# Attention and routing with the next decay made behind the scores, sums copied first, norms fused on VectorE, scores on 64-row tiles

### What does this kernel compute?

```
q = layernorm(x);  k = v = ctx
ifg = concat(q, k, v);  ig = ifg @ igate_w.T + igate_b;  fg = ifg @ fgate_w.T + fgate_b
cs = cumsum(log_sigmoid(fg));  log_D = tril(cs[:, None] - cs[None, :]) + ig[None, :]
m = max(log_D, -1);  D = exp(log_D - m)
C = (qh @ kh.T) / sqrt(32) * D
h = (C / (max(|sum C|, exp(-m)) + 1e-6)) @ vh
x = x + layernorm(h) * ln_scale
xf = layernorm(x).reshape(2048, 256)
logits = xf @ Wr + br;  top 2, softmax of the two
each expert takes its first 512 tokens in order (rank by cumulative count)
out = gelu(xg @ W1 + b1) @ W2 + b2;  final = sum of gate * out
return x + final
```

### Which lines change?

- Order: `log_decay` and its exponential for the next unit are issued behind the present unit's scores. The lags of the later stages shrink: x1 and its statistics at 3 (was 3 and 4), the second norm at 4 (was 5), transposes at 4 and router at 5 (was 7), ranking, slots and scatter at 6 (was 9, or 10 at the end). The transposed rows go to `ps_r` instead of `ps_t`. A batch's scatter is issued in two halves.
- Sums: the first half's sums are copied out by ScalarE (was VectorE); the second half's by VectorE as before.
- Norms: the heads' product is one instruction over both halves; VectorE takes the mean away and multiplies by `ln_scale` in one instruction, and multiplies by the deviation and adds x in another (was GpSimd, two). The second norm is a scale and bias on ScalarE (was VectorE). The factor 1/sqrt(32) is put into the queries.
- Scores: the block-diagonal queries are 2 blocks wide, not 4, written in 2 instructions with a mask of scales; each product takes 64 rows of the array and 256 columns, two such products for one of 128 rows and 512 columns. `cmat` holds the heads in another order, `place(h)`.
- The first expert's weight splits go ahead of the loop, apart from the low part of three pieces. `scores(0)` goes behind the transposes of the maxima.

In short (`slots_of` and `routing` are otherwise the code that stood in the loop):

```diff
+        def place(h):
+
+            k, j = divmod(h, HPC)
+            return ((j // 2) * 4 + k * 2 + j % 2) * P
...
-            nc.gpsimd.memset(q_diag[:, :, :, :, :], 0.0)
...
+            def scatter(b, halves):
+                pool.wait_ge(placed, b + 1)
...
+                for i in halves:
+                    for k in range(2):
+                        c = 2 * i + k
+                        nc.gpsimd.indirect_dma_start(
+                            slots, bass.IndirectOffsetOnAxis(ap=slot_i[:, b % 2, c:c + 1], axis=0),
+                            row[:, b % ROWS, i, :], None, bounds_check=E * CAP - 1, oob_is_err=False,
+                        ).then_inc(rows_out[b % 2], 16)
...
-            for step in range(STEPS + 1):
...
+                if (b := batch_at(step, 3)) is not None:
+                    pool.wait_ge(x1_stats, b + 1)
+                    if b >= 1:
+                        pool.wait_ge(row_ready, b)
+                    link(nc.gpsimd.tensor_scalar(rs_1[:, :], mv_1[:, :, 1], LN_EPS, None, ALU.add))
+                    link(nc.gpsimd.tensor_tensor(rs_1[:, :], rs_1[:, :], eps_half[:, 0:2], ALU.pow))
+                    for i in range(2):
+                        last = nc.gpsimd.tensor_scalar(nb_1[:, i:i + 1], mv_1[:, i, 0:1], rs_1[:, i:i + 1], -1.0, ALU.mult, ALU.mult)
+                    last.then_inc(x1_rstd, 1)
+                if step == UNITS + 1:
+                    scatter(5, [1])
+                if (b := batch_at(step, 6)) is not None:
+                    scatter(b, [0])
...
-                if (b := batch_at(step, 3)) is not None:
...
-                    link(nc.gpsimd.tensor_tensor(hh, hh, lns[:, :].unsqueeze(1).broadcast_to([P, 2, D]), ALU.mult))
-                    x1 = x_all[:, 2 * b:2 * b + 2, :]
-                    nc.gpsimd.tensor_tensor(x1, hh, x1, ALU.add).then_inc(x1_ready, 1)
...
-                b = batch_at(step, 9) if step < UNITS + 1 else batch_at(step, 10)
-                if b is not None:
-                    pool.wait_ge(placed, b + 1)
-                    if b == 0:
...
+                if (b := batch_at(step, 6)) is not None and b != 5:
+                    scatter(b, [1])
...
-                for j in range(HPC):
-                    last = nc.scalar.activation(q_diag[DH * j:DH * (j + 1), u % 2, :, j, :],
-                                                xcT[DH * j:DH * (j + 1), u, 0:KC, :], ACT.Copy)
-                    last.then_inc(q_ready, 1)
+                for a in range(2):
+                    last = nc.scalar.activation(q_diag[:, u % 2, :, a, :], xcT[:, u, 0:KC, :], ACT.Identity,
+                                                scale=q_side[:, a:a + 1])
+                last.then_inc(q_ready, 1)
...
+            first_high(range(3))
             act.wait_ge(a_turned, 1)
...
             diag_queries(1)
+            first_high(range(3, 5))
...
             nc.scalar.activation(kfac[:, :], kfac[:, :], ACT.Exp).then_inc(factors_ready, 1)
-
...
+            decay_exp(0)
+            for step in range(STEPS):
+                if (b := batch_at(step, 5)) is not None:
                     act.wait_ge(row_turned, b + 1)
                     if b >= 1:
                         act.wait_ge(router_done, b)
...
+                if (b := batch_at(step, 4)) is not None:
+                    act.wait_ge(x1_rstd, b + 1)
+                    if b >= ROWS:
+                        act.wait_ge(rows_out[(b - ROWS) % 2], 64 * ((b - ROWS) // 2 + 1))
+                    for i in range(2):
+                        last = nc.scalar.activation(row[:, b % ROWS, i, 0:D], x_all[:, 2 * b + i, :], ACT.Identity,
+                                                    bias=nb_1[:, i:i + 1], scale=rs_1[:, i:i + 1])
+                    last.then_inc(row_ready, 1)
...
+                if (b := batch_at(step, 6)) is not None and b <= 5:
+                    pair_exp(b)
+                if step + 1 < UNITS:
+                    decay_exp(step + 1)
...
+                            ACT.Copy, scale=SCALE).then_inc(state_ready, 1)
+                if (b := batch_at(step, 1)) is not None:
+                    act.wait_ge(o_done, 2 * b + 1)
...
+                    nc.scalar.activation(o_sb[:, 0, :].rearrange("p (h n) -> p h n", h=NH), turned_sums, ACT.Copy
+                                         ).then_inc(o_taken[0], 1)
...
+            first_low(range(2))
...
+            first_low(range(2, 5))
+
+            def slots_of(b):
+                dve.wait_ge(ranked, b + 1)
...
+                if b >= 2:
+                    dve.wait_ge(rows_out[b % 2], 64 * (b // 2))
...
+            def routing(b):
+                dve.wait_ge(router_done, b + 1)
+                if b >= 2:
+                    dve.wait_ge(gexp_ready, b - 1)
+                    dve.wait_ge(placed, b - 1)
...
+            def earlier_keys(b):
+
+                if b == 0:
+                    dve.wait_ge(factors_ready, 1)
+                    link(nc.vector.tensor_scalar(floor_n[:, :, :], floor_n[:, :, :], NORM_EPS, None, ALU.add))
+                dve.wait_ge(f_done, b + 1)
...
+            def heads_joined(b):
+
+                hh = h_sb[:, b % 2, :, :]
+                dve.wait_ge(f_taken, b + 1)
+                dve.wait_ge(o_done, 2 * b + 2)
+                nc.vector.tensor_tensor(o_sb[:, 1, :].rearrange("p (h n) -> p h n", h=NH), turned_sums,
+                                        f_sb[:, :].rearrange("p (h n) -> p h n", h=NH), ALU.add).then_inc(o_taken[1], 1)
+                dve.wait_ge(o_taken[0], b + 1)
+                dve.wait_ge(o_taken[1], b + 1)
+                osb = o_sb[:, :, :].rearrange("p i (h n) -> p (i h) n", h=NH)
+                dn = den[:, :, :].rearrange("p i h -> p (i h)")
+                link(nc.vector.scalar_tensor_tensor(out=dn, in0=osb[:, :, DH], scalar=-1.0, in1=osb[:, :, DH],
+                                                    op0=ALU.mult, op1=ALU.max))
+                link(nc.vector.scalar_tensor_tensor(out=den[:, :, :], in0=den[:, :, :], scalar=NORM_EPS,
+                                                    in1=floor_n[:, :, b * NH:(b + 1) * NH], op0=ALU.add, op1=ALU.max))
+                link(nc.vector.reciprocal(den[:, :, :], den[:, :, :]))
+                link(nc.vector.tensor_tensor(hh.rearrange("p i (h d) -> p (i h) d", h=NH), osb[:, :, 0:DH],
+                                             dn.unsqueeze(2).broadcast_to([P, 2 * NH, DH]), ALU.mult))
...
+                dve.wait_ge(h_stats, b + 1)
+                for i in range(2):
+                    last = nc.vector.scalar_tensor_tensor(out=hh[:, i, :], in0=hh[:, i, :], scalar=mv_h[:, i, 0:1],
+                                                          in1=lns[:, :], op0=ALU.subtract, op1=ALU.mult)
+                link(last)
+
+            def x1_of(b):
+
+                dve.wait_ge(h_rstd, b + 1)
+                for i in range(2):
+                    x1 = x_all[:, 2 * b + i, :]
+                    last = nc.vector.scalar_tensor_tensor(out=x1, in0=h_sb[:, b % 2, i, :], scalar=rs_h[:, i:i + 1], in1=x1,
...
+                last.then_inc(x1_ready, 1)
+                dve.wait_ge(x1_ready, b + 1)
+                for i in range(2):
+                    last = nc.vector.bn_stats(stat_1[:, i, :], x_all[:, 2 * b + i, :])
...
+                if b >= 1:
+                    dve.wait_ge(x1_rstd, b)
+                for i in range(2):
+                    last = nc.vector.bn_aggr(mv_1[:, i, :], stat_1[:, i, :])
+                last.then_inc(x1_stats, 1)
+
+            for step in range(STEPS):
...
+                    earlier_keys(b)
+                if (b := batch_at(step, 6)) is not None:
+                    slots_of(b)
+                if (b := batch_at(step, 2)) is not None:
+                    heads_joined(b)
...
+                    x1_of(b)
...
+                    routing(b)
+                if step < 3:
+                    first_low([5 + step])
...
-                pe.wait_ge(q_ready, HPC * (u + 1))
+                pe.wait_ge(q_ready, u + 1)
                 if u >= 1:
                     pe.wait_ge(c_ready, u)
                 for k in range(KC):
-                    last = mm(ps_s[:, k * 512:(k + 1) * 512], xcT[:, u, KC + k, :],
-                              q_diag[:, u % 2, k, :, :].rearrange("p j s -> p (j s)"), start=True, stop=True)
+                    for g in range(2):
+                        half = slice(64 * g, 64 * (g + 1))
+                        at = g * 512 + k * 2 * P
+                        last = mm(ps_s[:, at:at + 2 * P], xcT[half, u, KC + k, :],
+                                  q_diag[half, u % 2, k, :, :].rearrange("p j s -> p (j s)"), start=True, stop=True,
+                                  skip_group_check=True)
                 last.then_inc(s_done, 1)
...
-            scores(0)
...
             last.then_inc(m_turned, 1)
+            scores(0)
...
+                for n, h in enumerate(sorted(range(NH), key=place)):
                     r, q = divmod(b * NH + h, BH // 4)
```

(70 more changed lines are left out.)

224 lines of the change are left out of this document (79 added, 145 removed).

### What did one profiled run look like?

The page is one execution under the profiler, slowest core; times in us unless marked ns, Lnnn a source line. Parts: engine busy times, 40 slices in busy tenths (PEclk is TensorE's granted clock), DMA queues, the critical chain, the costliest instruction groups (busy, mean ns, idle before and its releaser), DMA issues.

```text
span 398.2 us, 6255 instructions
## 1 busy us (share of the span) xinstructions
PE 322.0 (81%) x2097; PEld 259.2 (65%) x2097; DVE 243.9 (61%) x648; ACT 199.9 (50%) x381; POOL 217.1 (55%) x273
## 2 busy tenths in 40 slices
PE   0798398988889883330599999999999999999970
PEld 0665264555646562220389999899999999998870
DVE  7641436789999997760157655676665666666410
ACT  1354258766575530000266666566666566665700
POOL 5260601445456684577056258486575947665670
PEclk9997579999999995555589999999999999999995
DMA  6930290000021212441744455346444553100120
GB/s 200 356 101 2 95 339 16 28 26 28 1 81 41 69 54 78 142 157 45 227 142 121 158 147 173 116 136 191 134 159 122 173 165 101 48 20 2 46 68 13
DMA packets 34248, 43.00 MB, mean 108 GB/s; under 512 B 4354, under 2 KB 27600, under 8 KB 34088
## 3 DMA queue, kind: packets, MB, share of 16 engines
q1 hardware_dynamic: 28648, 32.84, 27.0%
q0 software_dynamic: 4608, 9.53, 7.2%
q10 hardware_dynamic: 960, 0.23, 0.3%
HBM read 30.71 MB, written 14.81 MB: 114 GB/s over the span
## 4 chain that ended last, share of the span: by engine, by line
PE 61%; issue 9%; ACT 8%; DVE 8%; POOL 6%; DMA 5%; SPq 1%; POOLq 0%; ACTq 0%; DVEq 0%
PE ps_s L1058 23%; PE ps_a L1075 10%; PE ps_f L1075 5%; PE ps_o L1075 5%; POOL slots L431 4%; ACT q_diag L493 4%; DMA x_all<-in_x_dram 3%; PE ps_s L892 2%; PE ps_x L969 2%; DVE row L732 2%; PE ps_x L1037 2%; PE ps_a L1089 1%; ACT oT_sb L541 1%; PE ps_a L942 1%; PE ps_a L945 1%
## 5 line engine op out<-in xcount | busy, mean ns | idle before, releaser
L827 DVE TENSOR_TENSOR w_lo<-w_raw,w_hi 128x512 fp32r<-128x512 f32 x56 | 43.1, 769 | 59.3 <-ACT w_hi L578 59.3
L572 ACT ACTIVATE g_f<-ps_s,b_cols 128x512 f32<-128x512 f32 x64 | 44.1, 689 | 62.5 <-PE ps_s L1058 62.3
L457 POOL DMA_INDIRECT acc<-out_dram,token x32 | 36.2, 1132 | 32.0 <-DMA out_dram<-res,token 21.6
L1058 PE MATMUL ps_s<-x_hi,w_hi 128*128 128x512 f32 x128 | 52.3, 409 | 0.7 <-DVE x_lo L791 0.7
L834 DVE TENSOR_TENSOR g_lo<-g_f,g_hi 128x512 fp32r<-128x512 f32 x64 | 49.2, 768 | 5.2 <-ACT g_hi L582 5.2
L1058 PE MATMUL ps_s<-x_hi,w_lo 128*128 128x512 f32 x128 | 51.4, 402 | 0.0
L1058 PE MATMUL ps_s<-x_lo,w_hi 128*128 128x512 f32 x128 | 51.4, 402 | 0.0
L467 POOL DMA_INDIRECT out_dram<-res,token x32 | 33.7, 1053 | 31.4 <-DVE res L818 24.3
L431 POOL DMA_INDIRECT slots<-row,slot_i x32 | 31.9, 998 | 21.3 <-DVE row L778 13.2
L582 ACT ACTIVATE g_hi<-g_f 128x512 fp32r<-128x512 f32 x64 | 39.8, 622 | 0.3
L578 ACT ACTIVATE w_hi<-w_raw 128x512 fp32r<-128x512 f32 x56 | 34.8, 621 | 0.0
(11 more groups left out here) (214 smaller groups left out, 785.8 us busy)
## 6 DMA issues: line engine op xcount, KB each, us to landing
w_raw<-in_L_ffn_W_dram SPq DMA_DIRECT2D x64, 256.0 KB, 3.0
slots<-pad_row SPq DMA_DIRECT2D x1, 4160.0 KB, 14.9
xg<-slots SPq DMA_DIRECT2D x7, 520.0 KB, 3.9
x_all<-in_x_dram SPq DMA_DIRECT2D x4, 512.0 KB, 9.4
c_all<-in_ctx_dram SPq DMA_DIRECT2D x4, 512.0 KB, 9.7
out_dram<-x_all SPq DMA_DIRECT2D x8, 256.0 KB, 2.1
b_b<-in_L_ffn_b_dram SPq DMA_DIRECT2D x1, 1024.0 KB, 6.9
xg<-slots SPq DMA_DIRECT2D x4, 130.0 KB, 2.2
```

The source lines that it names most:

```text
L457: nc.gpsimd.indirect_dma_start(acc[:, t, :], None, out_rows, bass.IndirectOffsetOnAxis(ap=token[:, e % 3, t:t + 1], axis=0), bounds_check= ...
L572: nc.scalar.activation(g_f[:, g % 3, :], ps_s[:, (g % 2) * CAP:(g % 2 + 1) * CAP], ACT.Gelu, bias=b1_cols[:, g:g + 1]).then_inc(gelu_done, 1)
L827: nc.vector.tensor_tensor(w_lo[(e + 1) % 2][:, j, :], w_raw[:, j, :], w_hi[(e + 1) % 2][:, j, :].bitcast(F32), ALU.subtract).then_inc(w_lo ...
L1058: last = mm(bank, a, b[:, s, k, :], start=(n == 0), stop=(n == 3 * KC - 1))
```

### How long did it take before?

| | |
|---|---|
| time, median of 3 | 399.27 us |
| profiled execution, its own time | 399.98 us |
| its span | 398.2 us |
| busy: PE, DVE, ACT, POOL | 322.0, 243.9, 199.9, 217.1 us |
| DMA | 43.00 MB, 108 GB/s mean |

### What was expected?

The prediction took VectorE in order to bound the loop, with TensorE close behind. Savings of 2 us ahead of the loop, 10 in it and 16 in the tail made 28 us, giving 371 us, 8 in 10 between 361 and 382.

### What happened to the run time?

The kernel now needs 6.3% less time.

The changed kernel takes 374.31 us, median of 4 runs (373.0 to 375.24), against 399.27 us; the ratio is 0.9371, 95% interval 0.9336 to 0.9407, so 24.96 us are gone. The profiled execution took 373.96 us and its span is 372.2 us, 26.0 us under the 398.2 us of before.

| stretch | before, us | after, us | difference |
|---|---|---|---|
| start to first decay product | 51.57 | 49.15 | -2.42 |
| first to last decay product, 15 steps | 93.00 | 84.66 | -8.34 |
| last decay product to expert transpose | 49.63 | 34.80 | -14.83 |
| expert phase to the end | 204.0 | 203.6 | -0.4 |

A forecast was written before the change was run, and what follows sets the result against it.

The forecast's parts named there:

- The wait ahead of the loop: Ahead of the attention loop: moving the first unit's scores behind the maxima frees the cumulative sum, 2 us back.
- The splits of the weights: Ahead of the loop: the weight splits moved there fit into idle time of ScalarE and VectorE.
- The loop's size: First to last decay product: 5.0 us a step, 6.1 in the half with routing, about 83 us, 10 us less.
- Its bound: Attention loop: bound by VectorE in order, TensorE close behind, busy 14.23 and 13.84 of 15 us.
- The halves of 64 rows: Scores on TensorE in the loop: two 64-row halves at once take about 1.0 us a unit, from about 2.0.
- VectorE's relief: In the loop: VectorE loses row normalisation, a sums copy and most splits, about 3.6 us a batch, and gains 0.8.
- The tail's sum: Last decay product to first expert transpose: the last batch's own links sum to 34 us instead of 49.6.
- ranked four steps after its sums are joined, not seven: Routing tail: earlier ranking, without other batches' work between, as ground for 15.6 us less.
- The forecast way to a slower end: Loop: VectorE and ScalarE waits in order stretch each step to 8.5 us, 406 us in all; slower had chance 0.03.

### Why was the prediction right, and where its reasons fell short?

The forecast was 371 us with 361 to 382; measured were 374.31 us. It was a sum of three terms, 2 us ahead of the loop, 10 in it and 16 in the tail behind it; the traces show 2.42, 8.34 and 14.83 us, and 0.4 us in the expert phase. The total was right; inside two of the terms the reasons were partly wrong, and errors cancelled.

The main cause, stated outright: a batch's second half of work, from the joined sums to the scattered rows, became short and queues less behind GpSimd, so that the stretch behind the last decay product shrank by 14.83 us, from 49.63 to 34.80. This takes two parts of the change together: the norms on VectorE and ScalarE instead of GpSimd and VectorE, and the stages following in the same or the next step, with two of four scatters held back behind the deviation. Moving the heads' norm and the addition to x to VectorE alone, in the kernel before, brought 3.5 us. Putting just these back on GpSimd in the changed kernel took it to 401.4 us, with no gain left; making the statistics of x1 and the row a step later and the routing two steps later as well gave 385.0 us. So about 14 us (399.3 to 385.0) come with all else in the change, and about 11 us (385.0 to 374.3) with the short lags and VectorE's norms taken together; the short lags with GpSimd's norms ended 27 us above the changed kernel. Of the 11 us, the routing's two steps are 2.5 (376.8 us with the routing put back alone), the norms' engine with its one step the other 8.

- The wait ahead of the loop was read rightly, but what its removal brings is not shown. The prediction counted 2 us for the cumulative sum no longer waiting behind the first unit's scores. The sum started 2.8 us earlier (36.68 against 39.51 us), and the first decay product 2.42 us earlier. But in the kernel before with only the heads' norm moved, where this stretch is as it was, the first decay product came at 48.64 us, 2.93 us earlier than in the trace of before: the scores took 1.98 us there, not 3.78, at a granted clock of 1.00 from 30 to 40 us instead of 0.75. The kernels with the changed stretch reached it at 47.8 to 49.6 us. So the 2.42 us lie within what two traces of one and the same stretch differ by, and 1.8 us of that difference is the scores' time at the other clock. The splits of the weights did not make it longer.

- The loop's size was right (83 us forecast, 84.66 measured; 5.0 and 6.1 us a step in its halves forecast, 5.20 and 6.16 measured). Its bound, VectorE with TensorE close behind, was wrong for the first half, where most of the gain is: 5.68 of 8.34 us lie in the first eight steps. With each score product issued twice, which restores TensorE's old load, the kernel took 378.2 us, 3.9 more, and the loop grew by 5.1 us, all in the eight steps without full routing (46.71 against 41.56 us) and none in the seven with it (43.05 against 43.10); about 1 us of it is a lower clock in the first step. The halves of 64 rows did run side by side: a unit's scores took 1.14 us against 1.98, where 1.0 was forecast. The Trainium skill, TensorEngine Tiling (Array Packing), Key Properties, states that different tiles can load weights and multiply in parallel; the two rows agree.

- VectorE's relief was right in sign and too large in size. The prediction took 3.6 us a batch off VectorE and added 0.8. Its busy time in the loop fell by 3.9 us in all, from 76.4 to 72.5, in part because with the shorter lags five batches are ranked inside the loop instead of three. With the second norm put back on VectorE the kernel took 378.5 us and the loop grew by 4.3 us. The prediction priced that norm at 0.97 us an instruction, its time in the kernel before. Alone it takes 405 ns. The rest was time in which GpSimd's two instructions of 128x512 held it up, and it went with them, not with the move to ScalarE: with the heads' norm off GpSimd and the row norm left on VectorE it took 405 ns too. The Trainium skill, GPSIMD Engine Reference, Specifications, says that GpSimd's SBUF interfaces are shared with VectorE, with contention for VectorE instructions in a 2-port mode or with two SBUF inputs. The traces agree for a 128x8 addition of two inputs (1.83 against 0.16 us) and are in line with it for this norm (974 against 405 ns); in which mode the norm ran no run here shows.

- The tail's sum was right (34 us forecast, 34.80 measured), in part by luck. Its links in the trace are 9.7 us from the last decay product to the heads' statistics (7.5 forecast), 6.6 to the end of the row (5.5), 3.8 for transposes and router (5), 4.5 for routing and slots (4.5), 4.8 for the four scatters (5) and 5.4 for landing and load (6.5). The first is longer since the other batches' work, which the prediction took to be gone, still stands there: VectorE picks for one batch and ranks another from 136.8 to 140.6 us, before it joins the last sums.

- The reason given for the shorter tail, "ranked four steps after its sums are joined, not seven", falls short. With the routing put back by two steps the kernel took 376.8 us: the tail to the last scatter grew by 5.7 us, the loop gave 1.5 us back. So the lags explain most of the 6.5 us behind the row, by way of GpSimd's queue: 20 scatters stood behind the last decay product in the kernel before, 18 stand there with the routing put back, 14 in the changed kernel. The 8.3 us ahead of the row come from the norms' way and from GpSimd's order: x1 and the row no longer wait for two GpSimd instructions of 1.27 us and for an earlier batch's row norms of 2.7 us a pair, and the deviation stands behind two scatters, not four. Each was measured on the last batch's row: with the heads' norm alone moved in the kernel before it came 4.0 us earlier, and with all four scatters ahead of the deviation in the changed kernel 4.8 us later. In time the latter took 386.3 us, 12.0 us more, an unknown part of it by a lower clock in the loop. The split of the scatters, which the prediction did not price, is therefore among the largest single parts.

- The forecast way to a slower end, waits made in order inside a step, was real, though not as this kernel is built: with x1 on GpSimd the steps became 7.0 us on average (104.5 over 15) and the time 401.4 us. The norms on VectorE are what keeps the short lags from costing that. The prediction's price of this end does not add up: steps of 8.5 us make a loop of 127.5 us, 44.5 over the 83 forecast, and so about 416 us, not 406.

What stays open: whether the next unit's decay behind the scores brings anything. Put back to the start of its step the kernel took 375.8 us (373.6 to 378.8), not told apart from 374.3. The parts were undone one at a time and do not add up: 2.5 (routing later), 3.9 (scores twice), 4.2 (second norm on VectorE), 27.1 (heads' norm on GpSimd) and 12.0 us (four scatters together) are more than 25.0 in all. That each loss makes the others' waits longer would explain it; no run separates it. Open too is how much of each is TensorE's clock, which fell in the loops of most of these kernels and not in that of the changed one.

### What carries over to other kernels?

Shorten a stage's lag and the engine that makes its input together, not one by one: here the pair brought 11 us, while the engine's move alone, between the old lags, brought 3.5 us, and the short lags without it lost all 25 us. Where a queue of slow instructions (scatters of 1.28 us) shares an engine with a small link of the critical chain, put the link in the middle of the queue; that was worth 12 us here, the clock's share included. Ask of each half of a loop which engine bounds it: a product made nearly twice as fast paid about 4 us in one half and nothing in the other. Before crediting a small gain at the start of a kernel to an edit, look at the granted clock there in several traces: here two traces of an unchanged stretch differed by more than the 2.4 us in question, most of it with the clock.

### What did the runs show of the hardware?

Small elementwise work on VectorE was held until a GpSimd instruction of 128x512 ended. With x1 on GpSimd, an addition of 128x8 that starts at 110.92 us ends at 112.75; GpSimd runs a product of 128x256 from 110.88 us and then one of 128x512 that ends at 112.73, and the next such addition takes 0.16 us right behind it. A row norm of 405 ns took 974 ns on average in the kernel before, and 2.77 us for two beside two of 1.27 us; timeline of before:

```profile
146.85 2.77 DVE L732 TENSOR_SCALAR row<-x_all,mv,rs 128x256 f32<-128x256 f32 x2
...
146.86 1.27 POOL L415 TENSOR_TENSOR h_sb<-h_sb,lns 128x512 f32<-128x512 f32 x1
...
148.21 1.27 POOL L417 TENSOR_TENSOR x_all<-h_sb,x_all 128x512 f32<-128x512 f32 x1
```

The granted clock of TensorE answered to waits in the loop. In the profiled execution of the changed kernel it was 1.00 in every 10 us from 60 to 140 us; with x1 on GpSimd it was 0.66 to 0.87 in five of those eight. With four scatters together, stretch by stretch (length; busy time and instructions of TensorE, its weight loads, VectorE, ScalarE, GpSimd; granted clock, DMA share, GB/s):

```profile
84.00:88.00 4.00, 3.67 (x40) 2.92 (x39) 1.93 (x4) 1.57 (x3) 3.23 (x6) 1.00 0.28 102
88.00:91.00 3.00, 1.42 (x14) 0.89 (x11) 2.84 (x15) 0.00 (x0) 1.08 (x3) 1.00 0.25 87
91.00:94.00 3.00, 0.79 (x6) 0.73 (x7) 2.78 (x11) 2.17 (x6) 0.69 (x3) 0.76 0.00 0
94.00:98.00 4.00, 4.00 (x28) 3.25 (x28) 3.61 (x16) 2.70 (x8) 2.08 (x2) 0.50 0.11 36
```

TensorE was busy for 1.42 and 0.79 of two times 3 us, waiting for VectorE's counts and earlier keys; then its clock stood at the lower of its two levels (1.2 GHz for 2.4 GHz), and a unit's scores took 2.08 us instead of 1.14. So a wait of 2 us a batch can grow, and part of the 12 and 27 us of these two kernels is the clock's; how much was not separated. The Trainium skill, TensorE: Matmul & The Clock Gate, Part 1: The HAM clock gate, describes a gate that follows how busy the array is; these rows agree.
